# Moving the bias sums of a mixture layer from GpSimd to VectorE, with two reorderings

### What is the reference?

```python
h = gelu(embedding @ W0 + b0); h = gelu(h @ W1 + b1)
att = softmax(h @ W2 + b2)                       # 32 x 8
agg_w = einsum('bk,koi->boi', att, weight)       # "mix" in the kernel
agg_b = att @ bias_k                             # "agg" in the kernel, 32 x 32
cond = einsum('boi,bih->boh', agg_w, x) + agg_b[:, :, None]
attn = einsum('ds,td->st', w1, w2) * sparse_mask # "s" in the kernel
x = x + gelu(einsum('bds,st->bdt', cond, attn) + b2)
x = x + ffn(conv(x) + ctx + bias)                # grouped convolution, 9 taps, then the routed layer
```

### Which lines change?

VectorE makes `agg` (one multiply, one reduce, a copy to the high part, a subtraction) between its low parts of the third and the fourth weight chunk; GpSimd made it before in six operations and now only spreads it, the second group only when `mix` of group 0 is there. The matmul that spreads the softmax on rows goes behind the next four matmuls of `s`, and the copy of its result (`att_rows`) goes behind the low parts of the fourth chunk. The 1 MB load of group 1's `x1` waits for the four reads of group 0 (`main_in`), and the loads that stand behind it in the queue come later with it. One `edge_w2` subtraction goes behind `residual(0, 3)`.

```diff
@@ sync
             sp.wait_ge(keys_mm, 1)
+            sp.wait_ge(main_in, 64)
             load_x1(1)
@@ gpsimd
-            pool.wait_ge(soft, 5)
-            pool.wait_ge(bias_k_in, 16)
-            nc.gpsimd.tensor_tensor(agg_terms, att[:, :].unsqueeze(1).broadcast_to([B, C, KC]), bias_k_sb[:, :, :], ALU.mult).then_inc(agg_step, 1)
...
-            nc.gpsimd.tensor_copy(agg_parts[0:B, :], agg[:, :]).then_inc(agg_step, 1)
-            pool.wait_ge(agg_step, 5)
-            nc.gpsimd.tensor_tensor(agg_parts[B:2 * B, :], agg[:, :], agg_parts[0:B, :].bitcast(F32), ALU.subtract).then_inc(agg_step, 1)
             pool.wait_ge(agg_step, AGG_STEPS)
             pool.wait_ge(const_in, 16)
             for g in range(NG):
+                if g:
+                    pool.wait_ge(mix_ok, 1)
                 nc.gpsimd.tensor_tensor(bias_rhs[0:2 * B, g, :].rearrange("k (o b) -> k o b", b=BG),
@@ vector
             lo_of_w(2)
+            dve.wait_ge(bias_k_in, 16)
+            nc.vector.tensor_tensor(agg_terms, att[:, :].unsqueeze(1).broadcast_to([B, C, KC]), bias_k_sb[:, :, :],
+                                    ALU.mult).then_inc(agg_step, 1)
+            dve.wait_ge(agg_step, 1)
+            nc.vector.tensor_reduce(agg[:, :], agg_terms, AX.X, ALU.add).then_inc(agg_step, 1)
+            dve.wait_ge(agg_step, 2)
+            nc.vector.tensor_copy(agg_parts[0:B, :], agg[:, :]).then_inc(agg_step, 1)
+            dve.wait_ge(agg_step, 3)
+            nc.vector.tensor_tensor(agg_parts[B:2 * B, :], agg[:, :], agg_parts[0:B, :].bitcast(F32), ALU.subtract).then_inc(agg_step, 1)
+            lo_of_w(3)
             dve.wait_ge(att_mm, 1)
             nc.vector.tensor_copy(att_rows[:, :, :], att_rows_ps.rearrange("p (t k) -> p t k", t=NT)).then_inc(att_rows_ok, 1)
-            lo_of_w(3)
             dve.wait_ge(att_rows_ok, 1)
             dve.wait_ge(kernels_in, 16)
             mix_terms(0)
             mix_sums(0)
             dve.wait_ge(mix_ok, 1)
-
-            dve.wait_ge(agg_step, AGG_STEPS)
@@ vector, later
-            for g in range(NG):
-                nc.vector.tensor_tensor(edge_w2[0:2 * ER, g]...
+            nc.vector.tensor_tensor(edge_w2[0:2 * ER, 0]...
             residual(0, 3)
+            nc.vector.tensor_tensor(edge_w2[0:2 * ER, 1]...
@@ tensor
             for q in range(Q):
                 s_kind(w1_hi, w2_lo, 1, q)
+            pe.wait_ge(w1_hi_ok, 3)
+            wait_w2_hi(pe, 2)
+            for q in range(Q):
+                s_kind(w1_hi, w2_hi, 2, q)
             pe.wait_ge(soft, 8)
             pe.wait_ge(rows_ok, 1)
             pe.matmul(att_rows_ps, batch_rows_r[:, :], att_parts[:, :, :].rearrange("b t k -> b (t k)"),
                       start=True, stop=True).then_inc(att_mm, 1)
-            pe.wait_ge(w1_hi_ok, 3)
-            wait_w2_hi(pe, 2)
-            for q in range(Q):
-                s_kind(w1_hi, w2_hi, 2, q)
             pe.wait_ge(w1_lo_ok, 3)
@@ tensor, later
             pe.wait_ge(ctx_step, 2)
+            pe.wait_ge(att_rows_ok, 1)
             cond(0)
```

More of the change, by code:

```diff
@@ L31 @@
 RL = RP // Q
-AGG_STEPS = 6
+AGG_STEPS = 4
 ROUTER_SCALE = 1.0 / (C * float(P) ** 0.5)
@@ L681, in _ @@
             nc.vector.tensor_tensor(conv_lo[:, :], conv_raw[:, 0, :], conv_hi[:, 0, :].bitcast(F32), ALU.subtract).then_inc(conv_lo_ok, 1)
-            for g in range(NG):
-                nc.vector.tensor_tensor(edge_w2[0:2 * ER, g].rearrange("p g s o -> p (g s o)"), conv_raw[0:2 * ER, 1, :],
-                                        conv_hi[0:2 * ER, 1, :].bitcast(F32), ALU.subtract).then_inc(conv_lo_ok, 1)
+            nc.vector.tensor_tensor(edge_w2[0:2 * ER, 0].rearrange("p g s o -> p (g s o)"), conv_raw[0:2 * ER, 1, :],
+                                    conv_hi[0:2 * ER, 1, :].bitcast(F32), ALU.subtract).then_inc(conv_lo_ok, 1)
             residual(0, 3)
+            nc.vector.tensor_tensor(edge_w2[0:2 * ER, 1].rearrange("p g s o -> p (g s o)"), conv_raw[0:2 * ER, 1, :],
+                                    conv_hi[0:2 * ER, 1, :].bitcast(F32), ALU.subtract).then_inc(conv_lo_ok, 1)
             lo_of_weight(down_raw, down_hi, down_lo, down_hi_ok, down_ok, (0, 1))
```

### Where does the old version spend its time?

How to read it: one execution, slowest core, us unless ns; L and a number is a source line. 1 busy time by engine, 2 the same in 40 slices (tenths; PEclk the granted TensorE clock), 3 DMA queues, 4 the chain that set the end, 5 groups by cost and what they waited for, 6 DMA issues and landing times.

```text
span 128.8 us, 1658 instructions
## 1 busy us (share of the span) xinstructions
PE 125.0 (97%) x617; PEld 104.4 (81%) x617; DVE 90.8 (70%) x149; ACT 52.4 (41%) x90; POOL 7.6 (6%) x14
## 2 busy tenths in 40 slices
PE   6999999999999999999999999999999999999991
PEld 6876889888898878888788887888887888898891
DVE  3558999979799979999899995799902863002231
ACT  4379309989757295596104770340001520000000
POOL 1015960000000000000000000000000000000000
PEclk9999999999999999999999999999999999999999
DMA  3999999954799880043998000000350000000232
GB/s 137 253 381 361 405 417 417 396 230 104 189 248 275 244 369 41 0 96 67 227 229 193 3 0 0 0 0 0 129 201 1 0 0 0 0 0 5 96 142 88
DMA packets 14423, 19.14 MB, mean 149 GB/s; under 512 B 9136, under 2 KB 9808, under 8 KB 13520
## 3 DMA queue, kind: packets, MB, share of 16 engines
q1 hardware_dynamic: 14320, 18.53, 45.0%
q10 hardware_dynamic: 96, 0.51, 1.3%
HBM read 14.84 MB, written 4.19 MB: 148 GB/s over the span
## 4 chain that ended last, share of the span: by engine, by line
PE 94%; ACT 2%; DVE 1%; issue 0%; POOL 0%; POOLq 0%
PE bank L755 14%; PE bank L756 14%; PE bank L757 14%; PE bank L776 9%; PE bank L751 7%; PE bank L837 6%; PE bank L838 6%; PE bank L843 6%; PE bank L772 6%; PE bank L748 3%; PE bank L817 2%; PE bank L813 2%; PE bank L824 2%; PE bank L818 1%; PE bank L821 1%; PE bank L765 1%
## 5 line engine op out<-in xcount | busy, mean ns | idle before, releaser
L612 DVE TENSOR_TENSOR x<-bank,x 128x512 f32<-128x512 f32 x7 | 4.6, 684 | 14.9 <-PE bank L757 14.9
L756 PE MATMUL bank<-s_hi,cond_lo_sb 128*128 128x512 f32 (+1 forms) x36 | 13.2, 366 | 0.0
L755 PE MATMUL bank<-s_hi,cond_hi_sb 128*128 128x512 f32 (+1 forms) x36 | 13.2, 366 | 0.0
L757 PE MATMUL bank<-z_lo_sb,ffn_hi 128*128 128x512 f32 (+1 forms) x36 | 13.2, 365 | 0.0
L756 PE MATMUL bank<-z_hi_sb,ffn_lo 128*128 128x512 f32 (+1 forms) x36 | 13.2, 365 | 0.0
L757 PE MATMUL bank<-s_lo,cond_hi_sb 128*128 128x512 f32 (+1 forms) x36 | 13.2, 365 | 0.0
L755 PE MATMUL bank<-z_hi_sb,ffn_hi 128*128 128x512 f32 (+1 forms) x36 | 13.2, 365 | 0.0
L837 PE MATMUL bank<-z_hi_sb,down_hi 128*128 128x512 f32 x32 | 12.7, 397 | 0.0
L838 PE MATMUL bank<-z_hi_sb,down_lo 128*128 128x512 f32 x32 | 12.5, 390 | 0.0
L566 DVE STREAM_TRANSPOSE mask_sb<-bank 128x512 f32<-128x512 f32 x8 | 8.0, 1069 | 3.2 <-PE bank L824 3.2
L402 ACT CAST z_hi_sb<-mask_sb 128x512 fp32r<-128x512 f32 x8 | 5.0, 621 | 9.8 <-DVE mask_sb L566 9.8
(11 more groups left out here) (131 smaller groups left out, 259.6 us busy)
## 6 DMA issues: line engine op xcount, KB each, us to landing
x_sb<-in_x SPq DMA_DIRECT2D x8, 256.0 KB, 7.7
x<-in_x_t SPq DMA_DIRECT2D x2, 1024.0 KB, 8.2
spilled<-x SPq DMA_DIRECT2D x8, 256.0 KB, 3.2
x_sb<-spilled SPq DMA_DIRECT2D x8, 256.0 KB, 4.8
out<-x SPq DMA_DIRECT2D x7, 256.0 KB, 2.1
w_raw<-in_attn_w SPq DMA_DIRECT2D x4, 256.0 KB, 4.9
w_raw<-in_attn_w2t SPq DMA_DIRECT2D x4, 256.0 KB, 5.0
mask_sb<-in_mask SPq DMA_DIRECT2D x2, 512.0 KB, 7.0
```

The source lines that it names most:

```text
L755: pe.matmul(dst, lhs_hi, rhs_hi, start=first, stop=False)
L756: pe.matmul(dst, lhs_lo, rhs_hi, start=False, stop=False)
L757: return pe.matmul(dst, lhs_hi, rhs_lo, start=False, stop=last)
```

### What were the times without the change?

| what | before |
|---|---|
| time, median of 2 runs | 131.3 us (131.1 to 131.5) |
| profiled execution | 130.57 us, span 128.8 us |
| TensorE matmul (PE) busy | 125.0 us, 97% of the span |
| VectorE (DVE) busy | 90.8 us, 70% |
| ScalarE (ACT) busy | 52.4 us, 41% |
| GpSimd (POOL) busy | 7.6 us, 6% |
| share of TensorE in the chain that ended last | 94% |

### What was predicted before the run?

TensorE was taken to bound the kernel. A `mix` 0.3 to 0.5 us later outweighs the closed hole, with little gained from the later load: about plus 0.3 us, giving 131.6 us, range 130.6 to 132.5 us.

### Faster or slower?

Run time stayed within half a per cent, up by 0.48%.

The changed kernel takes 131.57 us (median of 32 executions, 131.09 to 132.31), the kernel before 130.95 us in the same comparison (31 executions). The ratio is 1.0048, 95% interval 1.0031 to 1.0066: about 0.6 us slower, small and clear of noise. Ratios are taken over the executions within 1.5% of the fastest of their kernel, so they are not the quotients of the medians shown beside them.

What follows compares the result with a forecast made beforehand.

Steps and rivals of the forecast that it cites:

- TensorE bounds, and only a hole in its stream counts: Whole kernel: TensorE's matmuls are busy 97% of the span, so only a hole appearing or closing there moves the end.
- The hole that closes: TensorE's 0.18 us wait for the softmax matmul: placed behind four further matmuls, it gives back 0.2 to 0.3 us.
- The work that VectorE gets: Four added operations ahead of `mix`: multiply and reduce 0.35 us each, copy and subtraction 0.2 us each, 1.2 us together.
- The time that comes back: VectorE without GpSimd beside it: 0.4 us back at the 32x64 cast and 0.5 us at the `mix` product.
- net, `mix` is 0.3 to 0.5 us later: VectorE's added work less the time back: `mix` 0.3 to 0.5 us later, TensorE waits, outweighing the hole that closes.
- the adverse case: GpSimd's spread holds up the fourth chunk's low parts, none of 1.2 us returns, `mix` wait over 1 us longer: 132.8 us.
- the rivals: Explanations tested afterwards, no chances given: only VectorE's 1.3 us of added work costs; or the reordered matmul or later load does.
- The later load of `x1`: Frees the convolution's reads, for which ScalarE waits 2.96 us but TensorE does not: at most a few tenths gained.

### Why was the prediction right, and the step of it that failed?

**The main cause.** The kernel became slower by 0.6 us (131.57 against 130.95 us, ratio 1.0048, interval 1.0031 to 1.0066) because `mix`, the mixed weights that VectorE makes, comes later and TensorE waits for it. `mix` was ready 1.06 us later after the softmax began, and 0.86 us of that is a hold-up and not work. GpSimd's first spread of the bias on columns now falls beside VectorE's low parts of the fourth weight chunk, and one 128x512 subtraction took 1.55 us instead of 0.69. With the spread replaced by a memset that releases the same waits (group 0 then lacks its bias), and all of VectorE's added work kept, the subtraction took 0.69 us, `mix` was only 0.20 us later than in the kernel before, and the ratio was 1.0007 (0.9975 to 1.0039).

**Number and direction.** The prediction was 131.6 us, within 130.6 to 132.5, and the measured time is 131.57. That the two agree so closely is luck: the prediction added 0.3 us to a median of 131.3 us of two executions, and the measured cost is 0.6 us on 130.95. Two errors of some 0.3 us cancel.

**TensorE bounds, and only a hole in its stream counts: right.** In eight profiles, of the kernel before, the changed one and the six variants, the time from the first matmul of `y` (the product of the mixed `cond` with `s`) to the end is 105.4 to 105.6 us, while `y` begins between 13.96 and 15.39 us after the softmax begins. What the change does to the time is decided before `y`.

**The hole that closes: right in itself, and worth nothing, as foreseen.** The matmul that spreads the softmax, which TensorE waited for 0.18 us, now stands behind four others and is no longer waited for. A later wait on the same engine decides.

**The work that VectorE gets: right.** The four operations for the bias sums, put at 1.2 us, took 1.30 us.

**The time that comes back: right.** With GpSimd's sums gone, the cast of the softmax took 0.18 instead of 0.61 us, the two low parts of the third chunk 0.69 and 0.68 instead of 0.83 and 0.78, and the `mix` product 0.69 instead of 1.20: 0.43 + 0.24 + 0.51 = 1.18 us, where 0.9 was expected.

**The step that failed: "net, `mix` is 0.3 to 0.5 us later".** It was 1.06 us later. The sum counted the places at which GpSimd leaves VectorE alone and not the new place at which it does not. That place stood only in the sentence on the adverse case: there the spread holds up the low parts of the fourth chunk and nothing comes back. The runs showed half of each: the hold-up happened, 0.86 us, and the 1.18 us did come back. 1.30 - 1.18 + 0.86 is 0.98 us, close to the 1.06.

**What separates the hold-up from the rivals.** With the sums back on GpSimd, both spreads right behind them and every other part of the change kept, the kernel took 130.68 us (ratio 0.9995), so neither the moved matmul nor the later load costs anything measurable. With the move of the sums alone, and the second spread behind `mix`, it took 131.60 us (ratio 1.0051): that one part gives the whole slowdown. With the spread put beside the reduce of `mix`, the subtraction took 0.69 us again and `mix` came 0.87 us earlier, but the kernel only reached 131.16 us (ratio 1.0021, 0.9992 to 1.0051), since TensorE then waited 0.42 us for the late bias. With both spreads at once, the product of `mix` was held too (1.83 instead of 1.22 us) and the kernel took 132.71 us (ratio 1.0145, 1.0107 to 1.0183).

**The later load of `x1`: right that little is gained.** The reads for the convolution were there 0.3 us earlier against TensorE, whose matmuls waited for them in neither kernel. With the load early again the time was 131.91 us (ratio 1.0074, 1.0042 to 1.0106), not to be told apart from the change.

**Open.** By the profiles `y` begins 1.05 us later after the softmax's start, and by the medians the kernel is 0.6 us slower (0.4 to 0.9). The fastest executions of the two, 130.12 and 131.09 us, are 0.97 us apart, close to the profiles; the slowest, 131.97 and 132.31 us, only 0.34. The start of the softmax itself lay anywhere from 8.85 to 10.07 us in the eight profiles, and only one execution of each kernel is profiled, so what narrows the gap in the slower executions was not settled.

### What carries over to other kernels?

Before work is moved between VectorE and GpSimd, write down beside which of VectorE's operations each remaining GpSimd operation will now run, and price that as a term of the sum: an operation that is off the critical path, here a spread whose result nobody needed until 2.6 us after its end, can stop one that is on it. Place it beside an operation that does not mind it (a reduce here), and then look whether its result has become the last one to arrive. A stop of this kind was not shown as waiting here: it is seen in the length of a row, set against the same form elsewhere in the trace.

### What did the runs show of the hardware?

The hold-up is whole and goes by order, not by shares. When the spread began first it kept its 1.05 us and the subtraction took 1.51; when a subtraction began first it kept its 0.69 us and the spread took 1.56. A 128x512 subtraction and a 128x1024 product, each with two operands in SBUF, were held until the spread ended: they ended 0.55 and 1.09 us after it, each 0.13 or 0.14 us less than it takes alone (0.69 and 1.22). A spread that began behind a 128x1024 reduce kept its 1.05 us and the reduce its 1.22, and a memset by GpSimd that began behind a subtraction did not wait for it: it ended after 0.52 us, ahead of the subtraction, which took 0.69. The Trainium skill, SBUF — State Buffer, section Who interferes with whom, states this as an exclusive lock on a port pair that the two engines share: a VectorE instruction with two SBUF inputs contends with a GpSimd instruction that reads SBUF, not with one that only writes, and whichever issues second waits for the whole instruction. The runs here agree in each of these points. By the same rule the spread beside the reduce should cost neither engine anything, and the reduce's 1.22 us and the spread's 1.05 us agree with it too. Two inputs are not the only case, though: in the kernel before, a 32x64 cast with one input that began behind GpSimd's 32x256 multiply took 0.61 us and ended 0.05 us after it, where it took 0.18 us in the changed kernel.
